# Expert tiles of a GNN and mixture-of-experts kernel: gathering each tile's rows by a table of nodes, in place of scattering all rows first

## The chip, the cores and the metric

The kernel runs on one core of a Trainium2 chip. The metric is the device time of one execution in microseconds (us), the median of several. The core has five engines with queues of their own: TensorE (PE, with its weight loads shown as PEld), VectorE (DVE), ScalarE (ACT), GpSimd (POOL) and SyncE (SP); DMAs are issued from the queues of SP, ACT and POOL.

## The reference

A graph of 3125 nodes with 256 features and 50000 edges passes through four residual blocks, each on the layer-normed features: two graph convolutions; a mixture of 8 experts; graph attention with 8 heads; and a feed-forward block on the top half of the nodes. The change lies in the second:

```python
gate_logits = x_flat @ Wg + bg + bias
topk_vals, topk_idx = jax.lax.top_k(gate_logits, 2)
topk_w = softmax(topk_vals)
combine = (one_hot(topk_idx, 8) * topk_w[..., None]).sum(axis=1)
h = relu(einsum('td,edh->teh', x_flat, W1) + b1)      # 256 -> 512
y = einsum('teh,ehd->ted', h, W2) + b2                # 512 -> 256
out = einsum('ted,te->td', y, combine)
```

Every node goes to its two best experts, with weights from a softmax over the two logits.

## The kernel before

Nodes are laid out in blocks of 128 (`P`), one node per partition. 3125 nodes fill `FULL` = 24 blocks and part of another; `BLOCKS` = 26 with one of padding. The program is a row of stages. Each is a `Block` in which every engine has its own instruction stream, and a barrier of all engines stands between two stages; `recycle()` (L99) adds two more barriers around clearing the semaphores. Inside a stage the order is written out by hand: an engine waits for a semaphore's count, and a DMA raises its semaphore by 16 when it has landed.

The stages around the change, in order:

1. The first convolution (L480 to L1005). SP stores the counted edges (`cg_d`) and, between them, zeros over all of `zs_d`, a DRAM table of 58 x 128 rows of 1 KB (L536 to L540).
2. The second convolution (L1191 to L1265), in which SP also loads all experts' weights (`moe_loads`), and the norm's statistics.
3. The gate projection (`project`, L1010, called at L1311). ACT norms a block, PE turns it and multiplies it with the 256 x 8 gate weights, DVE keeps the normed block in `Z` in SBUF and adds the biases. `project` has an option `stores` that lets SP store each finished block to DRAM, and wait at the end until all have landed; it isn't used here.
4. Picking (L1339 to L1424). POOL makes three iotas. DVE, each operation waiting for the one in front, finds the two best experts of each node; PE counts with two matmuls (`pr`, `pc`); DVE works out for every node and choice its *place*: nodes of one expert lie one behind the other, every expert starts a new tile of 128 places, and there are `MT` = 56 tiles at most. The result is `place_i` (L1408) and `expert_of`, the expert of every tile (L1413).
5. The scatter (L1427 to L1457). ACT copies a block of `Z` and its two places into one of five buffers; POOL sends two indirect DMAs per block, each writing 128 rows of 1 KB to their places in `zs_d`. There are 25 blocks, so 50 indirect DMAs, and POOL waits at the end until all have landed.
6. The expert stage (L1459 to L1609). For each of 56 tiles SP loads 128 consecutive rows of `zs_d` into one of two buffers `zin` (L1483); PE turns them (`turn_z`), ACT copies, PE multiplies with the tile's expert's first weights (`hidden`), DVE adds the bias, PE turns the result, ACT applies the relu, PE multiplies with the second weights (`result`), DVE adds the bias and POOL stores the tile to `y_d` (L1497). The load of tile n waits until tile n - 2 has been turned. PE's order is: turn tile 0, turn tile 1, `hidden(0)`, and then for each n `turn_h(n)`, `hidden(n + 1)`, `turn_z(n + 2)`, `result(n)`.
7. `recycle()`, and the stage in which POOL gathers each node's two result rows from `y_d` by `place_i` (L1712), 50 indirect DMAs, and the attention's projections follow.

Two kinds of one-hots elsewhere in the kernel are of use below. At L751 and L756 the first convolution compares bf16 numbers with keys that are stored twice, one beside the other, so that the innermost dimension of both operands has two adjacent elements. At L2132 the attention compares f32 lane numbers with a key that is repeated 128 times with a step of zero. At L2126 a `tensor_scalar` compares a bf16 row with one number per partition.

## Time and profile before

| | us |
|---|---|
| median of 3 runs | 1996.33 (1993.98 to 2000.67) |
| the profiled execution | 2007.63 |
| its span | 2006.0 |
| PE busy | 1601.2 (80% of the span) |
| DVE busy | 1279.7 (64%) |
| POOL busy | 754.1 (38%) |
| ACT busy | 664.3 (33%) |

The span is the time from the first to the last instruction of the profiled execution; the rest of its own time lies around it. Shares of busy time are averages over stages with different limits. "Idle before" a group is the idle time of its engine just in front of it, with what ended it. Engines with a q behind the name (SPq, PEq) are the sequencers that issue; issuing a DMA isn't counted as busy. A matmul's length in the profile includes its way through the array, so that matmuls overlap in the records.

### The profile page before, as it was taken

What the parts mean: (1) busy time and instruction counts of PE and PEld (TensorE: products, weight loads), DVE (VectorE), ACT (ScalarE), POOL (GpSimd) and SP (SyncE); (2) the same over time, 40 slices, a digit from 0 to 9 for tenths busy, and PEclk for the clock granted to TensorE, in tenths of its full rate; (3) what the DMA queues carried; (4) which work ended last, traced back from release to release, by engine and by line L of the source; (5) the groups of instructions that cost most, each with busy time, mean ns of one, the idle gap of its engine ahead of it and who ended that gap; (6) DMA issues with size and microseconds to landing.
All of it is one profiled execution on the core that took longest, in us unless ns stands there. A gap on an engine that the chain in (4) does not pass through costs nothing. (4 is left out here: it accounts for less than half of the span.)

```text
span 2006.0 us, 34693 instructions
## 1 busy us (share of the span) xinstructions
PE 1601.2 (80%) x8997; PEld 1147.9 (57%) x8998; DVE 1279.7 (64%) x2625; ACT 664.3 (33%) x1643; POOL 754.1 (38%) x798
## 2 busy tenths in 40 slices
PE   3499999699966059999396888888888888729997
PEld 2366777566636036666275555555555555517886
DVE  8787666512255012222496888998988898594982
ACT  3555555500004212222142233333233333546332
POOL 7300000011000721111543777777777773445100
PEclk9699999899985569999798799999999998879998
DMA  5346322145570212211355777777777773300001
GB/s 154 25 141 219 122 116 105 50 156 189 195 247 0 98 65 64 64 63 60 106 191 168 230 216 212 206 209 207 210 211 212 213 207 93 121 0 35 0 0 64
DMA packets 117353, 263.11 MB, mean 131 GB/s; under 512 B 23870, under 2 KB 67251, under 8 KB 116795
## 3 DMA queue, kind: packets, MB, share of 16 engines
q0 software_dynamic: 41856, 133.37, 23.1%
q1 hardware_dynamic: 66703, 119.51, 17.6%
q10 hardware_dynamic: 8652, 8.43, 1.4%
q8 instruction: 78, 1.28, 0.3%
q14 instruction: 64, 0.52, 0.1%
HBM read 198.15 MB, written 63.49 MB: 130 GB/s over the span
## 5 line engine op out<-in xcount | busy, mean ns | idle before, releaser
L1986 PE MATMUL a_pm<-a_msg,a_oh 128*128 128x264 f32 x832 | 294.5, 468 | 0.0
L2056 ACT ACTIVATE a_total<-a_pm x416 | 162.4, 390 | 369.5 <-PE a_pm L1986 334.1
L1929 POOL DMA_INDIRECT early<-kv_d,src_i x198 | 222.2, 1122 | 105.3 <-issue 58.8
L1963 PE MATMUL a_pq<-a_Q,a_oht 128*128 x1248 | 204.3, 298 | 44.7 <-DVE a_oht L2126 25.4
L1963 PEld LDWEIGHTS a_pq<-a_Q,a_oht 128*128 128x128 bf16 x1248 | 125.4, 102 | 133.9 <-issue 101.0
L313 PE MATMUL b_pc<-G,X 128*128 128x384 bf16 x925 | 196.4, 326 | 0.0
L584 ACT ACTIVATE X<-b_pb 128x400 bf16<-128x400 f32 x296 | 148.5, 504 | 116.4 <-PE b_pb L924 116.1
L756 DVE TENSOR_TENSOR early<-iota_k,slot_key 128x1600 bf16<-128x1600 bf16 x148 | 146.4, 989 | 55.1 <-PE b_pb L924 54.9
L924 PE MATMUL b_pb<-early,oh_b 128*128 128x200 bf16 x1184 | 156.0, 253 | 16.1 <-DVE early L756 11.2
L1929 POOL DMA_INDIRECT X<-kv_d,src_i x130 | 150.2, 1155 | 39.6 <-issue 39.6
L1986 PEld LDWEIGHTS a_pm<-a_msg,a_oh 128*128 128x128 f32 x832 | 139.0, 209 | 33.6 <-issue 10.2
L1585 DVE TENSOR_TENSOR m_hid<-m_ph,m_b 128x512 f32<-128x512 f32 x56 | 38.7, 692 | 174.4 <-PE m_ph L1514 174.4
L924 PEld LDWEIGHTS b_pb<-early,oh_b 128*128 x1184 | 109.9, 98 | 60.6 <-issue 26.4
L2117 DVE TENSOR_REDUCE a_L<-a_qk 128x16 f32<-128x512 f32 x208 | 139.6, 671 | 2.0
L313 PE MATMUL e_pc<-G3b,c_ring 128*128 128x384 bf16 x825 | 139.5, 326 | 0.0
L1203 POOL MEMSET X<- 128x512 f32 x1 | 0.5, 525 | 355.3 <-PE e_pc L313 355.3
L1984 PE MATMUL a_pm<-a_none,identb 128*128 128x4 bf16 x416 | 73.3, 176 | 53.4 <-issue 22.0
L1497 POOL DMA_DIRECT2D y_d<-m_y x56 | 30.4, 544 | 216.3 <-DVE m_y L1591 194.2
L313 PEld LDWEIGHTS e_pc<-G3b,c_ring 128*128 128x128 bf16 x825 | 80.8, 98 | 49.5
L1514 PE MATMUL m_ph<-m_w,m_zt 128*128 x224 | 108.8, 609 | 0.0
L1929 POOL DMA_INDIRECT late<-kv_d,src_i x88 | 97.0, 1102 | 26.8 <-issue 26.5
L1529 PE MATMUL m_py<-m_w,m_ht 128*128 x448 | 106.0, 380 | 0.8 <-ACT m_ht L1566 0.8
(407 smaller groups left out, 3071.8 us busy)
## 6 DMA issues: line engine op xcount, KB each, us to landing
cg_d<-X SPq DMA_DIRECT2D x33, 800.0 KB, 3.4
c_ring<-cg_d SPq DMA_DIRECT2D x33, 800.0 KB, 4.4
a_dlrow<-dlr_d SPq DMA_DIRECT2D x26, 512.0 KB, 5.9
m_w<-in_L_ffn_W SPq DMA_DIRECT2D x16, 512.0 KB, 9.3
zs_d<-zero SPq DMA_DIRECT2D x7, 1024.0 KB, 6.2
m_zin<-zs_d SPq DMA_DIRECT2D x56, 128.0 KB, 2.0
y_d<-m_y POOLq DMA_DIRECT2D x56, 128.0 KB, 2.0
kv_d<-a_kv SPq DMA_DIRECT2D x26, 260.0 KB, 2.3
```

The lines of the kernel that those rows point to most:

```text
L313: last = nc.tensor.matmul(pc[n % 2][:, 0:PARTS * HID], counts[:, a_, :], G3[:, a_, :], start=(a_ == 0), stop=(a_ == SB - 1))
L584: nc.scalar.activation(c_held[:, j % HELD, :, lo:lo + NPB * W].rearrange("p a (s w) -> p s a w", w=W), pb[n % 4][:, 0:NPB * KEYS].rearrang ...
L756: nc.vector.tensor_tensor(key_ring[:, u % 4, :, :].rearrange("p n (c d) -> p n c d", d=2), iota_k[:, :].rearrange("p (c d) -> p c d", d=2) ...
L924: last = nc.tensor.matmul(pb[n % 4][:, s * KEYS:(s + 1) * KEYS], oh_b[:, h * P:][:, bass.ds(at[k], P)], key_ring[:, u % 4, 2 * k + h, :], ...
L1514: last = nc.tensor.matmul(phid[k][:, :], zt[:, k, c, :], w1[:, bass.ds(at + c * EH, EH)], start=(c == 0), stop=(c == KC - 1))
L1529: last = nc.tensor.matmul(py[k][:, 0:D], ht[:, k, c, :], w2[:, bass.ds(at + c * D, D)], start=(c == 0), stop=(c == HC - 1))
L1929: pool.indirect_dma_start(kvr[g % KV // 2][:, g % 2, :], None, kv_d[:, :], bass.IndirectOffsetOnAxis(ap=src_i[:, g:g + 1], axis=0))\
L1963: done = nc.tensor.matmul(pq[p % PQ][:, k, :], oht[:, i % 2, 2 * j + k, :], q_rows[:, m * D:][:, bass.ds(where[k], D)], start=(k == 0 and ...
L1984: nc.tensor.matmul(pm[:, VW:][:, bass.ds(banks["ahead"][k % 8], 4)], identb[:, :], none[:, 0:4], start=True, stop=False, skip_group_check= ...
L1986: nc.tensor.matmul(pm[:, bass.ds(banks["at"][k % 8], VW)], oh[:, k, :], msg[:, s % MSGS, :], start=False, stop=False, skip_group_check=Tru ...
L2056: nc.scalar.activation(total[:, bass.ds(banks["to"][k % 8], VW)], pm[:, bass.ds(banks["of"][k % 8], VW)], ACT.Copy).then_inc(taken, 1)
L2117: nc.vector.tensor_reduce(L[:, i % 2, 2 * j:2 * j + 2, :], qk[:, p % 2, :, :].rearrange("p k (n d) -> p k n d", d=HD), AX.X, ALU.add)\
```

## The change

The zero fills of `zs_d`, the copy of `Z` into buffers and the 50 scatters are gone, and so is `zs_d`. Instead:

- The gate projection stores every normed block to a DRAM table `z_d` of 26 x 128 rows, from SP.
- Picking builds a table `node_at` of 128 x 56 integers: for each place of each tile, the node that lies there. A node's place is split into its lane (the lower 7 bits) and its tile (the rest). For each of 25 blocks and two choices DVE makes a one-hot of the lane (128 wide) and one of the tile (56 wide), and the latter twice: times the block number and times the lane number of the node. PE multiplies the two one-hots, 50 matmuls of 128 x 112 summed in one PSUM tile, in two portions (`CUTS`, blocks 0 to 11 and 12 to 24), and DVE joins the two halves to 128 x block + lane. A place that no node has gives node 0. One more iota on POOL and two casts on DVE prepare the numbers.
- In the expert stage POOL gathers the 128 rows of a tile from `z_d` by a column of `node_at`, under the same wait as the load had; the loop over tiles is unrolled. SP stores the results, and waits at the end for its stores.

```diff
@@ first convolution, SP
-                    if t < MT + 2 and j >= HELD:
-                        m = min(ZT, MT + 2 - t)
-                        sp.dma_start(zs_d.rearrange("(t p) f -> p t f", p=P)[:, t:t + m, :],
-                                     zero[:, :].unsqueeze(1).broadcast_to([P, m, D])).then_inc(moe_in, 16)
-                        t += m
@@ gate projection
-            project("gate", Z, KC, [(wg, EXP)], add_bg, 1, norm_of=X)
+            project("gate", Z, KC, [(wg, EXP)], add_bg, 1, norm_of=X, stores=((z_d, Z),))
@@ picking
+                PLACED = FULL + 1
+                CUTS = [0, PLACED // 2, PLACED]
+                pn = ph2.enter_context(nc.psum_tensor("m_pn", [P, 2, MT], F32))
+                    pool.iota(block_f[:, :], pattern=[[1, BLOCKS]], base=0, channel_multiplier=0,
+                              allow_small_or_imprecise_dtypes=True).then_inc(order_set, 1)
-                    dve.wait_ge(order_set, 3)
+                    dve.wait_ge(order_set, 4)
...
+                    link(nc.vector.tensor_copy(lane_b[:, :], lane[:, :]))
+                    link(nc.vector.tensor_copy(block_b[:, :], block_f[:, :]))
                     dve.wait_ge(gap_exp, 1)
...
+                    flat = place_i[:, :, :].rearrange("p b i -> p (b i)")
+                    link(nc.vector.tensor_scalar(part_i[:, 0, :], flat, P - 1, None, ALU.bitwise_and))
+                    link(nc.vector.tensor_scalar(part_i[:, 1, :], flat, 7, None, ALU.arith_shift_right))
+                    link(nc.vector.tensor_copy(part_b[:, :, :], part_i[:, :, :]))
+                    for lo, hi in zip(CUTS, CUTS[1:]):
+                        n = hi - lo
+                        some = slice(2 * lo, 2 * hi)
+                        nc.vector.tensor_tensor(oh_lane[:, some, :], lane_b[:, :].unsqueeze(1).broadcast_to([P, 2 * n, P]),
+                                                part_b[:, 0, some].unsqueeze(2).broadcast_to([P, 2 * n, P]), ALU.is_equal)\
+                            .then_inc(oh_set, 1)
+                        link(nc.vector.tensor_tensor(oh_tile[:, some, :],
+                                                     lane_b[:, 0:MT].unsqueeze(1).broadcast_to([P, 2 * n, MT]),
+                                                     part_b[:, 1, some].unsqueeze(2).broadcast_to([P, 2 * n, MT]), ALU.is_equal))
+                        nc.vector.tensor_tensor(by_tile[:, 0, some, :].rearrange("p (b i) t -> p b (i t)", i=2),
+                                                oh_tile[:, some, :].rearrange("p (b i) t -> p b (i t)", i=2),
+                                                block_b[:, lo:hi].unsqueeze(2).broadcast_to([P, n, 2 * MT]), ALU.mult)\
+                            .then_inc(oh_set, 1)
+                        nc.vector.tensor_scalar(by_tile[:, 1, some, :], oh_tile[:, some, :], number[:, 0:1], None, ALU.mult)\
+                            .then_inc(oh_set, 1)
...
+                    dve.wait_ge(nodes_set, 1)
+                    link(nc.vector.tensor_scalar(node_f[:, :], pn[:, 0, :], float(P), None, ALU.mult))
+                    link(nc.vector.tensor_tensor(node_f[:, :], node_f[:, :], pn[:, 1, :], ALU.add))
+                    link(nc.vector.tensor_copy(node_at[:, :], node_f[:, :]))
@@ picking, PE
+                    for n, (lo, hi) in enumerate(zip(CUTS, CUTS[1:])):
+                        pe.wait_ge(oh_set, 3 * (n + 1))
+                        for j in range(2 * lo, 2 * hi):
+                            last = nc.tensor.matmul(pn[:, :, :], oh_lane[:, j, :], by_tile[:, :, j, :], start=(j == 0),
+                                                    stop=(j == 2 * PLACED - 1))
+                    last.then_inc(nodes_set, 1)
@@ the scatter stage, L1427 to L1457, is removed
@@ expert stage
+                @block.gpsimd
+                def _(pool):
+                    for n in range(MT):
+                        wait_count(pool, z_turned, n - 1)
+                        pool.indirect_dma_start(zin[:, n % 2, :], None, z_d[:, :],
+                                                bass.IndirectOffsetOnAxis(ap=node_at[:, n:n + 1], axis=0)).then_inc(z_in[n % 2], 16)
                 @block.sync
                 def _(sp):
...
+                    with sp.Fori(0, MT // 2) as i:
                         for k in range(2):
+                            sp.wait_ge(y_ready, 2 * i + k + 1)
+                            sp.dma_start(tile_rows(y_d, 2 * i + k), y[:, k, :]).then_inc(y_out[k], 16)
                     for k in range(2):
-                        pool.wait_ge(y_out[k], 16 * (MT // 2))
+                        sp.wait_ge(y_out[k], 16 * (MT // 2))
```

## Rows read from the trace of the kernel before

**Rows 1.** The timeline (start, length, engine, line, operation) where picking ends.

```profile
651.23 0.18 DVE L1413 TENSOR_SCALAR m_expert_of<-m_passed 1x58 int32<-1x58 f32 x1
```

**Rows 2.** Groups by line in 636 to 722 us: busy us, mean ns, idle and releasers.

```profile
L1453 POOL DMA_INDIRECT zs_d<-o_stage,o_ix x50 | 48.3, 965 | 32.7 <-ACT o_stage L1441 17.8 <-issue 14.6 <-DMA zs_d<-o_stage,o_ix 0.3
```

**Rows 3.** The timeline from the last scatter to the first expert matmuls.

```profile
715.60 0.96 POOL L1453 DMA_INDIRECT zs_d<-o_stage,o_ix  x1 [0.31 <-DMA zs_d<-o_stage,o_ix]
722.65 3.29 SPq L1483 DMA_DIRECT2D m_zin<-zs_d  x3
...
725.26 0.29 PEld L1507 LDWEIGHTS m_pz<-ident,m_zin 128*128 128x128 f32 x2 [0.27 <-DMA m_zin<-zs_d]
...
725.96 1.22 PE L1514 MATMUL m_ph<-m_w,m_zt 128*128 x1
```

**Rows 4.** DMA issues of the run: count, KB each, median us from issue to landing.

```profile
m_zin<-zs_d SPq DMA_DIRECT2D x56, 128.0 KB, 2.0
y_d<-m_y POOLq DMA_DIRECT2D x56, 128.0 KB, 2.0
...
zs_d<-o_stage,o_ix POOLq DMA_INDIRECT x50, 2.4
```

**Rows 5.** Windows: length, busy us of five engines, PEclk, DMA share, GB/s.

```profile
718.00:722.60 4.60, 0.00 (x0) 0.00 (x0) 0.00 (x0) 0.00 (x0) 0.00 (x0) 0.50 0.00 0
740.87:945.93 205.06, 205.06 (x901) 142.05 (x900) 55.82 (x100) 49.08 (x100) 27.12 (x50) 1.00 0.20 64
965.00:969.80 4.80, 0.00 (x0) 0.00 (x0) 0.00 (x0) 0.00 (x0) 0.00 (x0) 0.68 0.00 0
```

**Rows 6.** Waits inside the expert stage, 740 to 950 us: total, times, longest.

```profile
POOL y_d L1497 <- DVE m_y L1591: 181.1, 51, 3.8
```

**Rows 7.** The timeline at the end of the expert stage.

```profile
961.64 0.42 DVE L1591 TENSOR_TENSOR m_y<-m_py,m_b 128x256 f32<-128x256 f32 x1 [2.75 <-PE m_py L1529]
962.80 0.54 POOL L1497 DMA_DIRECT2D y_d<-m_y  x1 [2.51 <-DVE m_y L1591]
```

**Rows 8.** The timeline at a boundary where POOL had long been idle.

```profile
1080.08 0.17 DVE L2244 MEMSET a_none<- 128x134 uint32 x1 [0.38 <-PEq L1645]
...
1080.64 0.95 POOL L1929 DMA_INDIRECT early<-kv_d,src_i  x1 [45.25 <-POOLq L1645]
```

**Rows 9.** The longest wait from 60 to 400 us, most of it the first convolution.

```profile
ACT X L584 <- PE b_pb L924: 116.1, 285, 1.3
```

**Rows 10.** The timeline from the gate projection's end into picking.

```profile
633.33 0.17 DVE L1309 TENSOR_TENSOR m_logit<-m_logit,m_bias 128x8 f32<-128x8 f32 x1
...
634.26 0.43 POOL L1343 IOTA m_spare<- 128x52 f32 x1
634.65 0.95 POOL L1345 IOTA m_tile_of<- 128x464 f32 x1
```

**Rows 11.** Tile i_ring, gathered from y_d: landing us, min, median and max.

```profile
DMA to landing us min/median/max: 2.7/2.9/5.2
```

**Rows 12.** Groups of the pick stage by form, 636 to 652 us.

```profile
L1383 DVE COPY m_counts<-m_pc 128x208 f32<-128x208 f32 x1 | 0.6, 568 | 0.8 <-PE m_pc L1424 0.8
...
L1407 DVE TENSOR_TENSOR m_place_f<-m_place_f,m_spare 128x52 f32<-128x52 f32 x1 | 0.2, 212 | 0.0
```

**Rows 13.** DVE's groups by form, over the whole run.

```profile
L756 DVE TENSOR_TENSOR early<-iota_k,slot_key 128x1600 bf16<-128x1600 bf16 x148 | 146.4, 989 | 55.1 <-PE b_pb L924 54.9
...
L2132 DVE TENSOR_TENSOR a_oh<-lane,dl 128x1024 f32<-128x1024 f32 x52 | 62.9, 1209 | 0.0
...
L751 DVE TENSOR_TENSOR oh_b<-iota_b,tile_b 128x1024 bf16<-128x1024 bf16 x49 | 33.7, 688 | 12.4 <-PE b_pb L924 12.0
...
L2126 DVE TENSOR_SCALAR a_oht<-a_dlrow,number 128x2048 bf16<-128x2048 bf16 x26 | 19.2, 740 | 1.6 <-DMA a_dlrow<-dlr_d 1.6
```

**Rows 14.** Windows over bf16 matmuls of 128 columns, at two clocks.

```profile
400.00:404.00 4.00, 4.00 (x44) 4.00 (x42) 0.00 (x0) 1.79 (x3) 0.00 (x0) 0.56 0.00 0
404.00:406.00 2.00, 1.68 (x27) 1.33 (x24) 0.00 (x0) 1.63 (x3) 0.00 (x0) 1.00 0.03 8
```

More of the change, by code:

```diff
@@ L188, in gnn_program @@
         assert HC * D == PART and (FULL + 1) % GROUP == 0
-        ZT = 8
-        ZERO_PARTS = -(-(MT + 2) // ZT)
-        zs_d = nc.dram_tensor("zs_d", [(MT + 2) * P, D], F32, kind="Internal").ap()
+        z_d = nc.dram_tensor("z_d", [NODES, D], F32, kind="Internal").ap()
         y_d = nc.dram_tensor("y_d", [(MT + 2) * P, D], F32, kind="Internal").ap()
@@ L529, in _ @@
                                  allow_slow_non_contiguous=True).then_inc(brk_out, 16)
-                t = 0
                 for j in range(STORED):
@@ L535, in _ @@
                         .then_inc(held_out[j % HELD], 16)
-                    if t < MT + 2 and j >= HELD:
-                        m = min(ZT, MT + 2 - t)
-                        sp.dma_start(zs_d.rearrange("(t p) f -> p t f", p=P)[:, t:t + m, :],
-                                     zero[:, :].unsqueeze(1).broadcast_to([P, m, D])).then_inc(moe_in, 16)
-                        t += m
-                assert t == MT + 2
                 sp.dma_start(y_d[MT * P:(MT + 2) * P, :].rearrange("(t p) f -> p t f", p=P),
@@ L545, in _ @@
                     sp.wait_ge(held_out[m], 16 * len(range(m, STORED, HELD)))
-                sp.wait_ge(moe_in, 16 * (ZERO_PARTS + 1))
+                sp.wait_ge(moe_in, 16)
                 sp.wait_ge(tables_out, TABLES_OUT)
@@ L1161, in gnn_program @@
             expert_of = sb("m_expert_of", [1, MT + 2], I32)
+            node_at = sb("m_node_at", [P, MT], I32)
             def moe_loads(sp):
@@ L1300, in _ @@
                 def _(sp):
-                    sp.wait_ge(moe_in, 16 * (6 + ZERO_PARTS + 2 * EXP))
+                    sp.wait_ge(moe_in, 16 * (6 + 2 * EXP))
             def add_bg(dve, b, po, chain, at):
@@ L1332, in gnn_program @@
                 passed = sb2("m_passed", [1, MT + 2])
+                PLACED = FULL + 1
+                CUTS = [0, PLACED // 2, PLACED]
+                lane_b = sb2("m_lane_b", [P, P], BF16)
+                block_f = sb2("m_block_f", [P, BLOCKS])
+                block_b = sb2("m_block_b", [P, BLOCKS], BF16)
+                part_i = sb2("m_part_i", [P, 2, BLOCKS * 2], I32)
+                part_b = sb2("m_part_b", [P, 2, BLOCKS * 2], BF16)
+                oh_lane = sb2("m_oh_lane", [P, PLACED * 2, P], BF16)
+                oh_tile = sb2("m_oh_tile", [P, PLACED * 2, MT], BF16)
+                by_tile = sb2("m_by_tile", [P, 2, PLACED * 2, MT], BF16)
+                node_f = sb2("m_node_f", [P, MT])
+                pn = ph2.enter_context(nc.psum_tensor("m_pn", [P, 2, MT], F32))
+                oh_set, nodes_set = sem("m_oh_set"), sem("m_nodes_set")
+                assert MT <= P and BLOCKS <= 256 and P <= 256
                 pr = ph2.enter_context(nc.psum_tensor("m_pr", [P, BLOCKS, EXP], F32))
@@ L1471, in gnn_program @@
                     sem(f"m_{n}") for n in ("z_turned", "zt_set", "h_set", "hid_set", "h_turned", "ht_set", "y_set", "y_ready"))
-                may_store = sem("m_may_store")
                 block = ph2.enter_context(nc.Block())
@@ L1477, in tile_rows @@
                     return t[bass.ds(n * P, P), :]
+                @block.gpsimd
[4 more added lines that the diff above has]
+                                                bass.IndirectOffsetOnAxis(ap=node_at[:, n:n + 1], axis=0)).then_inc(z_in[n % 2], 16)
                 @block.sync
                 def _(sp):
-                    def load(n, k, turns):
-                        wait_count(sp, z_turned, turns)
-                        sp.dma_start(zin[:, k, :], tile_rows(zs_d, n)).then_inc(z_in[k], 16)
-                    load(0, 0, 0)
-                    load(1, 1, 0)
-                    with sp.Fori(0, MT // 2 - 1) as i:
-                        for k in range(2):
-                            load(2 * i + k + 2, k, 2 * i + k + 1)
-                @block.gpsimd
-                def _(pool):
-                    with pool.Fori(0, MT // 2) as i:
-                        for k in range(2):
-                            pool.wait_ge(y_ready, 2 * i + k + 1)
-                            pool.sem_inc(may_store, 1)
-                            pool.dma_start(tile_rows(y_d, 2 * i + k), y[:, k, :]).then_inc(y_out[k], 16)
+                    with sp.Fori(0, MT // 2) as i:
+                        for k in range(2):
+                            sp.wait_ge(y_ready, 2 * i + k + 1)
+                            sp.dma_start(tile_rows(y_d, 2 * i + k), y[:, k, :]).then_inc(y_out[k], 16)
                     for k in range(2):
-                        pool.wait_ge(y_out[k], 16 * (MT // 2))
+                        sp.wait_ge(y_out[k], 16 * (MT // 2))
                 @block.tensor
```

28 lines of the change are left out of this document (removed).

## The prediction

> **What bounds the kernel now.** I read the page's queues first, then the stretch that the change touches in order of time, then the stretch's groups, the waits, and the windows. The chain of the page reaches back only to 1807 us and says nothing of this stretch, so I followed the stages. They are separated by barriers, so what a stage loses is lost to the whole.
>
> The pick stage (L1349 to L1424) ends with the DVE operation of L1413 at 651.41 us. The scatter stage follows [rows 1]. Its 50 scatters take 0.97 us each with 0.30 us of issue between them [rows 2]. The reader should see that POOL's issuing is the bound here: 48.3 us busy plus 14.6 us of issue, 62.9 of the 64 us from picking's end to the last scatter's start. That one starts at 715.60 [rows 3] and lands 2.4 us later [rows 4], at 718.0; then for 4.6 us no engine and no DMA engine works at all [rows 5], and only at 722.65 does SP issue the first load of an expert tile. The first hidden-layer matmul (L1514) starts at 725.96 [rows 3]. So 74.55 us lie between the end of picking and the first useful expert matmul.
>
> The expert stage itself is bound by PE: in 205.06 us, 50 tiles, PE is busy the whole time at full clock, 4.10 us a tile [rows 5]. In that stretch's waits nobody waits for a DMA, and the longest is POOL's for the DVE that makes the result to be stored [rows 6]. Its end is a second empty stretch: the last y store, issued by POOL at 962.80, lands 2.0 us later [rows 4, 7], and then 965.0 to 969.8 is empty [rows 5].
>
> Why these gaps? Where POOL had sent no DMA for 45 us before a boundary, DVE's next operation came 0.38 us after its last (its idle time in the row), and POOL's idle time of 45.25 us is that pause [rows 8]. Both gaps of over 4 us stand behind a POOL DMA that was among the last things in its stage. I take it that POOL closes its DMA queue at a stage's end, for about 4.65 - 0.38 = 4.3 us from landing to going on, and that this can be hidden if POOL's last DMA comes early.
>
> **The change, part by part.**
>
> *Removed: the scatter stage.* With it go the 74.55 us, of which the start of the expert stage has to be paid again (below).
>
> *Removed: the zero fills of zs_d.* SP issues them in the first convolution. The waits there are first of all ACT's for PE, 116.1 us, and none is for a store [rows 9]. I cost them at nothing; the cover is that convolution's PE and DVE work. Below nothing: 7.25 MB less traffic could speed neighbours, bound 0 to 1 us; I take 0.
>
> *Added: z_d stores in the gate projection.* 26 stores of 128 KB on SP, idle there. They go with the blocks, every 1.2 us, and delay nothing but the end: the last one can be issued only when the last logits are taken (633.50 us [rows 10]) and the stage waits for its landing. A 128 KB store lands in 2.0 us [rows 4]: +2.1 with the barrier waiting behind it. Bounds: 2.0 and 5.2 (the worst landing of a gather of that size [rows 11]).
>
> *Added: one iota on POOL.* DVE waits for the last iota (635.60) before it starts [rows 10]. The nearest is the one of 52 elements, 0.43: +0.4.
>
> *Added, hidden: the two casts lane_b and block_b*, some 0.4 us in place of the 0.8 us that DVE idles for m_pc [rows 12]. If they outgrow it, +0.2 at most.
>
> *Added: splitting the places*, two integer operations of 52 elements and a cast of 104. The nearest row is 0.21 for 52 elements [rows 12]; three with their gaps of 0.03: +0.7 (bounds 0.6 and 0.9).
>
> *Added: the one-hots.* Two halves of 12 and 13 blocks: two-input operations of 3072, 1344 and 1344 elements, then of 3328, 1456 and 1456, and a tensor_scalar of 1344 and of 1456. No row has this exact form: bf16 with one element repeated along the innermost dimension. Two families bound it. The f32 one-hot of L2132 repeats one element in the same way: 1024 elements in 1.209, and an f32 operation of 52 in 0.212 [rows 12, 13], so 1.03 ns an element plus 0.16. The bf16 one-hots of L751 and L756, whose keys are stored twice and read in pairs, take 0.688 for 1024 and 0.989 for 1600 [rows 13], 0.52 ns plus 0.15. The tensor_scalar is like L2126 (2048 in 0.740 [rows 13]): I take 0.55 and 0.60. At the first rate the halves are 3.31 + 2 x 1.54 + 0.55 = 6.9 and 3.57 + 2 x 1.65 + 0.60 = 7.5, together 14.4; at the second 4.0 + 4.3 = 8.3. I take 14.4, since L2132 is the row whose access pattern is the new operations' own; 8.3 stays as the low end.
>
> The Trainium skill (Vector Engine (DVE) Microarchitecture Reference, section Performance modes) says that an operation with two inputs handles two 16-bit values at a time only if every operand steps by one in its innermost dimension, and reports one element read 16 times as running at one value a cycle. By it the sum is 14.4; by the bf16 rows alone it would be 8.3. No row of this trace shows it for bf16, so the run will decide.
>
> *Added: 50 matmuls of 112 columns.* The 24 of the first half run while DVE makes the second. The 26 of the second start when DVE ends. With 128 columns, bf16, PE did 44 in 4.00 us at a mean clock of 0.56 and 27 in 1.68 us busy at full clock [rows 14]. After the pick stage, in which PE does next to nothing, it should be the lower of its two levels (1.2 and 2.4 GHz), about 0.10 each: 2.7 plus 0.2 to the end, 2.9 (1.6 at full clock). DVE meanwhile does L1410 to L1413, which took 1.5 before as well, so +1.4 (bounds 0.1 and 1.6).
>
> *Added: node_at*, three DVE operations behind the matmuls on 56 elements, two of them from PSUM: by 0.57 for 208 from PSUM and 0.21 for 52 from SBUF [rows 12] about 0.25 each, +0.8.
>
> These together are 2.1 + 0.4 + 0.7 + 14.4 + 1.4 + 0.8 = 19.8.
>
> *The start of the expert stage.* DVE's last operation to POOL's first indirect DMA: 0.94 at another boundary (1080.08 - 0.38 = 1079.70 to 1080.64 [rows 8]). The two first gathers go one behind the other, 1.27 apart [rows 2]. A gather of 128 rows of 1 KB lands in 2.9 [rows 11]. PE turns both tiles before the first matmul of L1514, which came 0.70 behind the second turn's start [rows 3]. Sum 0.94 + 1.27 + 2.9 + 0.70 = 5.8.
>
> Gain at the start: 74.55 - 5.8 - 19.8 = 48.9.
>
> *Moved: loads from SP to POOL, stores from POOL to SP.* Gather n is queued on POOL behind the wait for turn n - 2, nothing else is behind it, and it has two tiles, 8.2 us, for 0.96 + 2.9 - so 4 us to spare. y stores on SP wait only for y_ready and take 2.0 of 8.2 us. The steady 4.10 us a tile stays.
>
> *The end of the expert stage.* POOL's last gather is issued behind the turn of tile 53, four tiles before the end, about 945, its queue can close by 952, and the barrier then waits for SP's last store alone. The 4.3 us go, and SP should issue sooner than the 0.74 us that POOL took from m_y's end (962.06) to its store at 962.80 [rows 7]: 0.5 more. Gain 4.8 (bounds 0 and 5.2).
>
> **Sum.** 48.9 + 4.8 = 53.7 us. The profiled execution took 2007.63 us (span 2006.0, 1.6 around it), 11.3 above the median; its own time would become 1953.9. From the median: 1996.33 - 53.7 = 1942.6.
>
> **Rivals.**
> - *The one-hots run at the pairs' rate.* For: they are bf16. Against: the repeated element. 6.1 us less: 1936.5.
> - *POOL's close isn't hidden:* it is paid at the barrier whenever POOL used its queue in the stage, or SP's last store costs as much. For: both gaps stand in stages with POOL DMAs. Against: the boundary of [rows 8] is short, and POOL had sent 50 gathers in that stage. 1996.33 - 48.9 = 1947.4.
> - *The gathers pace the tiles.* A tile's gather may start only when the tile two in front has been turned, so the loop is issue, landing, turn. It decides from 8.2 us on. With the worst landing seen for such a gather, 5.2 [rows 11], it is 1.0 + 5.2 + 0.5 = 6.7 us, still under it. If rows repeated in a gather or y stores on the same DMA engines brought it to 12 us, 54 tiles would cost 1.9 us more each, 103 us: 1942.6 + 103 = 2046, slower than before. It is slower than before from 10.2 us on.
> - *The table is much dearer than its rows* (the one-hots at four times the f32 rate, or the matmuls queueing behind their loads), eating 50 us: about 1993, no change. Nothing in the rows speaks for it.
>
> **How the numbers follow.** Forecast 0.66; pairs' rate 0.14; close not hidden 0.13; gathers pace 0.04; table too dear 0.03. From 0.3%, 6 us, a measurement of this kernel tells a change. Faster: 0.66 + 0.14 + 0.13 = 0.93, plus half of the last case, 0.94; same 0.02; slower 0.04. The range takes the low end of the one-hots and of the matmuls (6.1 and 1.3 less) and the high ends of the close, a slow first landing (4.8 and 2.3 more), the stores' tail, and 3 us of the median's own spread: 1931 to 1955.
>
> **What would show it.** The first L1514 matmul should start near 677 us, the oh_lane operations take 3.3 and 3.6 us (1.8 and 1.9 by the rival), 26 matmuls stand between DVE's last one-hot and node_at, each tile still takes 4.10 us with no PE wait for m_zin, and no stretch of over 2 us is empty at the end of the expert stage. A PE idle time behind a gather in every tile, or an empty 4 us behind the last y store, would prove me wrong.

## The result, and the profile after the change

The changed kernel takes 1934.74 us (median of 4 runs, 1931.63 to 1942.16), the kernel before 1997.55 us (4 runs, 1993.98 to 2000.67). The ratio is 0.969, with a 95% interval of 0.966 to 0.972: faster by 62.8 us where 53.7 were forecast. The time lies inside the range of 1931 to 1955, 7.9 us under the 1942.6 that was forecast for it.

The profiled execution of the changed kernel took 1934.41 us, its span 1931.8. It lies on its median, while the profiled execution of before was 10 us above its own. So the two spans differ by 74.2 us, more than the kernels do. For this reason the kernel before was profiled once more (1996.21 us, span 1994.6). The lengths between the barriers of each stage, in us, read from the barriers' releases in the three traces (the norm's statistics, 21.2 to 21.3 in all three, and the clearing of semaphores between stages are left out):

| stage | before | before again | after |
|---|---|---|---|
| first convolution (with the zero fills) | 377.6 | 376.6 | 369.3 |
| second convolution | 196.4 | 196.1 | 194.8 |
| gate projection | 32.5 | 32.6 | 34.8 |
| picking (after: with the table of nodes) | 18.1 | 18.1 | 35.1 |
| scatter | 70.8 | 70.5 | - |
| experts | 247.2 | 245.0 | 242.1 |
| weighted sum of the experts' rows, attention's projections | 109.1 | 109.8 | 109.5 |
| attention | 638.0 | 632.2 | 630.8 |
| end of the attention block (division, skip, norm) | 87.1 | 83.6 | 86.2 |
| feed-forward on the top half of the nodes | 198.6 | 199.4 | 198.3 |

Three things are to be read from it. Gate to experts take 368.6 and 366.2 us before and 312.0 after: 56.6 and 54.2 less, against the forecast's 53.7. The first convolution is 7.3 to 8.3 us shorter, which was costed at nothing. And attention, whose code is untouched, took 638.0 and 632.2 us in two executions of one kernel. It is 7.2 us shorter in after than in the first profile of before, and 5.8 of such a difference can come from one execution to the next. The windows over that stage (length, busy us of PE, PEld, DVE, ACT, POOL, granted clock, DMA share, GB/s) in before, before again and after show no other work, only a clock that is a little higher in the shorter ones:

```profile
1079.90:1717.90 638.00, 532.13 (x2812) 347.75 (x2812) 550.61 (x1102) 188.35 (x573) 469.33 (x416) 0.91 0.69 199
```

```profile
1077.00:1709.20 632.20, 525.74 (x2812) 343.27 (x2812) 550.43 (x1102) 188.16 (x573) 466.33 (x416) 0.92 0.70 201
```

```profile
1013.60:1644.40 630.80, 524.20 (x2812) 343.01 (x2812) 550.34 (x1102) 188.65 (x573) 468.35 (x416) 0.92 0.71 201
```

Now the stretch that the change is about. The timeline of after (start, length, engine, line, operation), from the one-hots to the first expert products; it answers to [rows 1, 3]:

```profile
642.89 3.36 DVE L1427 TENSOR_TENSOR m_oh_lane<-m_lane_b,m_part_b 128x3072 bf16<-128x3072 bf16 x1
646.16 1.55 DVE L1430 TENSOR_TENSOR m_oh_tile<-m_lane_b,m_part_b 128x1344 bf16<-128x1344 bf16 x1
647.75 1.56 DVE L1433 TENSOR_TENSOR m_by_tile<-m_oh_tile,m_block_b 128x1344 bf16<-128x1344 bf16 x1
649.22 0.56 DVE L1437 TENSOR_SCALAR m_by_tile<-m_oh_tile,number 128x1344 bf16<-128x1344 bf16 x1
649.71 3.62 DVE L1427 TENSOR_TENSOR m_oh_lane<-m_lane_b,m_part_b 128x3328 bf16<-128x3328 bf16 x1
...
656.53 0.59 DVE L1437 TENSOR_SCALAR m_by_tile<-m_oh_tile,number 128x1456 bf16<-128x1456 bf16 x1
657.18 2.61 PE L1462 MATMUL m_pn<-m_by_tile,m_oh_lane 128*128 128x112 bf16 x26 [4.92 <-DVE m_by_tile L1437]
659.90 0.22 DVE L1445 TENSOR_SCALAR m_node_f<-m_pn 128x56 f32<-128x56 f32 x1 [1.35 <-PE m_pn L1462]
660.15 0.21 DVE L1446 TENSOR_TENSOR m_node_f<-m_node_f,m_pn 128x56 f32<-128x56 f32 x1
660.40 0.19 DVE L1447 CAST m_node_at<-m_node_f 128x56 int32<-128x56 f32 x1
661.80 1.07 POOL L1490 DMA_INDIRECT m_zin<-z_d,m_node_at  x1 [33.89 <-POOLq L1306]
663.17 0.96 POOL L1490 DMA_INDIRECT m_zin<-z_d,m_node_at  x1 [0.30 <-issue]
664.75 0.69 PE L1508 MATMUL m_pz<-ident,m_zin 128*128 128x128 f32 x2 [4.96 <-DMA m_zin<-z_d,m_node_at]
...
666.43 1.20 PE L1515 MATMUL m_ph<-m_w,m_zt 128*128 x1
```

The chain is the one forecast, link by link: one-hots, then 26 matmuls alone, then three small operations, then a gather and its landing. In the expert stage (the windows of after, columns as above) PE is as full as in [rows 5], 50 tiles in 205.00 us, and at the end only 2.2 us are left without work on an engine, in which SP's last store still lands (the DMA share is 0.18, where it was 0.00 before):

```profile
680.00:885.00 205.00, 205.00 (x901) 142.05 (x900) 55.66 (x101) 49.09 (x100) 47.37 (x50) 1.00 0.20 64
900.90:903.10 2.20, 0.00 (x0) 0.00 (x0) 0.00 (x0) 0.00 (x0) 0.00 (x0) 0.75 0.18 63
```

The last m_y of after, as in [rows 7], and what SP does next, behind the stage's barriers:

```profile
900.46 0.42 DVE L1592 TENSOR_TENSOR m_y<-m_py,m_b 128x256 f32<-128x256 f32 x1 [3.13 <-PE m_py L1530]
904.13 0.33 SPq L1683 DMA_DIRECT2D src_i<-srct_d  x1
```

From the end of the last m_y to the release of the barrier it is 7.7 us before (962.06 to 969.8) and 2.2 after (900.88 to 903.1). The traces also hold GpSimd's close of its queue itself, as an instruction named DRAIN that isn't counted as busy: in the kernel before it runs from 965.03 to 969.66 us, up to the barrier, and in the changed kernel from 882.95, beside the issue of the last gather, to 889.46. There 13.6 us still pass until the barrier: it is hidden.

What the first convolution shows. There PE's sequencer loads numbers from the table where_b in SBUF into its registers, 148 times, four numbers at a time (1x592 in all); each load says where the next eight matmuls into b_pb (L924 before, L915 after) find an operand. The instructions on where_b in 130 to 200 us (count, ns min, median and max), in before and in after:

```profile
L931 PEldq TENSOR_LOAD <-where_b x35: 330/658/1051, 131.2 to 199.3; - x35
```

```profile
L922 PEldq TENSOR_LOAD <-where_b x41: 330/335/781, 129.4 to 199.3; - x41
```

This is the stretch in which SP issues the eight fills, 7.25 MB in all (134.2 to 191.4 us); the reader sees the typical register load take twice as long there. Summed over all 148, it is 68.9 us before, 68.4 before again and 60.5 after: 8.4 and 7.9 us, and the stage differs by 8.3 and 7.3. PE is what bounds this stretch; without the fills it is busy all the time, and gets more done. The windows of before and after, columns as above:

```profile
134.00:192.00 58.00, 55.11 (x423) 37.94 (x421) 49.26 (x76) 28.53 (x57) 0.00 (x0) 1.00 0.65 229
```

```profile
134.00:192.00 58.00, 58.00 (x489) 45.08 (x488) 53.27 (x84) 33.06 (x66) 0.00 (x0) 1.00 0.30 122
```

The waits in 130 to 192 us of before say who pays (total, times, longest); after has no weight load that waits for issue:

```profile
ACT X L584 <- PE b_pb L924: 31.3, 62, 1.0
PEld b_pb L924 <- issue: 9.6, 19, 0.7
DVE oh_b L751 <- PE b_pb L924: 6.8, 17, 0.7
```

```profile
ACT X L575 <- PE b_pb L915: 26.6, 71, 0.7
DVE early L747 <- PE b_pb L915: 3.6, 5, 0.9
DVE oh_b L742 <- PE b_pb L915: 0.8, 2, 0.4
```

### The profile page after: what moved, and what is told of

The parts are those of the page before. It is cut to its first block and busy times, and to the rows that moved or that the text cites. A ratio compares the mean times of both kernels' runs of the same rounds, so it can differ in the third digit from the quotient of the medians.

```text
span 1931.8 us, 34510 instructions
## 1 busy us (share of the span) xinstructions
PE 1589.4 (82%) x9047; PEld 1146.7 (59%) x9048; DVE 1294.8 (67%) x2641; ACT 652.0 (34%) x1593; POOL 728.4 (38%) x749
## 5 line engine op out<-in xcount | busy, mean ns | idle before, releaser
L1987 PE MATMUL a_pm<-a_msg,a_oh 128*128 128x264 f32 x832 | 287.3, 460 | 0.1
L311 PE MATMUL b_pc<-G,X 128*128 128x384 bf16 x925 | 196.4, 326 | 0.0
L915 PE MATMUL b_pb<-early,oh_b 128*128 128x200 bf16 x1184 | 153.2, 253 | 13.2 <-DVE early L747 11.2
L915 PEld LDWEIGHTS b_pb<-early,oh_b 128*128 x1184 | 109.6, 98 | 50.8 <-issue 16.1
L1490 POOL DMA_INDIRECT m_zin<-z_d,m_node_at x56 | 53.2, 950 | 203.0 <-PE m_pz L1508 168.8
```

The source lines that it names most:

```text
L311: last = nc.tensor.matmul(pc[n % 2][:, 0:PARTS * HID], counts[:, a_, :], G3[:, a_, :], start=(a_ == 0), stop=(a_ == SB - 1))
L915: last = nc.tensor.matmul(pb[n % 4][:, s * KEYS:(s + 1) * KEYS], oh_b[:, h * P:][:, bass.ds(at[k], P)], key_ring[:, u % 4, 2 * k + h, :], ...
L1987: nc.tensor.matmul(pm[:, bass.ds(banks["at"][k % 8], VW)], oh[:, k, :], msg[:, s % MSGS, :], start=False, stop=False, skip_group_check=Tru ...
```

## The experiments

All times are medians; ratios are to the kernel before, run on the same chip. Their 95% intervals reach 3 to 7 us to either side, so smaller steps are read from the stages of the traces.

### Are the fills the 8 us?

**The fills back in the changed kernel.**

```diff
+        zs_d = nc.dram_tensor("zs_d", [(MT + 2) * P, D], F32, kind="Internal").ap()
...
                 for j in range(STORED):
                     ...
+                    if t < MT + 2 and j >= HELD:
+                        m = min(ZT, MT + 2 - t)
+                        sp.dma_start(zs_d.rearrange("(t p) f -> p t f", p=P)[:, t:t + m, :],
+                                     zero[:, :].unsqueeze(1).broadcast_to([P, m, D])).then_inc(moe_in, 16)
+                        t += m
```

> The changed kernel with the eight zero fills of a table put back where the kernel before has them (SyncE, behind a held store, in the first convolution); nothing reads that table. Theory: removing the fills is what shortened the first convolution by 8.3 us (377.6 to 369.3 between its barriers), because TensorE's register loads of the table where_b take up to 1.05 us beside the fills and 0.33 elsewhere. Then this kernel takes 1934.7 + 8 = 1943 us (1941 to 1944.5), ratio to before 0.973, its first convolution lasts 377 to 378 us, and the waits with TensorE's weight loads issuing late are back. Rival: the fills cost nothing, as the prediction had it, and the 8.3 us is how two profiled executions differ. Then 1934.7 us, ratio 0.969, and a first convolution of 369 to 370 us.

1941.69 us, ratio 0.972 (0.970 to 0.974): 7.0 us above the changed kernel. The two intervals touch (the changed kernel's is 0.966 to 0.972), so it is the stage that shows it: the first convolution takes 376.6 us, 7.3 more, its register loads 68.7 us in all. In the three profiles with the eight fills there it takes 376.6 to 377.6 us, in all ten without them 366.7 to 369.4. The waits are back, in 130 to 192 us:

```profile
PEld b_pb L925 <- issue: 8.8, 17, 0.7
```

**Each fill twice.**

```diff
+                        sp.dma_start(zs2_d.rearrange("(t p) f -> p t f", p=P)[:, t:t + m, :],
+                                     zero[:, :].unsqueeze(1).broadcast_to([P, m, D])).then_inc(moe_in, 16)
```

> The same with each fill issued twice, to two tables: 16 MB in place of 8. Theory (traffic of the fills slows the register loads): the loads are slow for about twice as long, so 8 us more than with eight fills, about 1951 us, ratio 0.977, and a first convolution of about 385 us; if the slow loads depend on there being a fill under way and the two of a pair run side by side in the same time, less than that, down to 1943 us. Rival (fills free): 1934.7 us and 369 to 370 us.

1947.14 us, ratio 0.974 (0.972 to 0.976), first convolution 382.9 us: 5.5 and 6.3 us more than with eight fills, where 8 were expected. The register loads take 75.4 us in all, 6.7 more. The price grows with the traffic, a little less than in proportion. The typical register load of this stretch is now three times as long:

```profile
L935 PEldq TENSOR_LOAD <-where_b x32: 331/976/1120, 130.0 to 198.9; - x32
```

**The fills in the second convolution**, in the changed kernel and in the kernel before (there with the old place left out):

```diff
+                            if 4 <= i < 4 + ZERO_PARTS:
+                                t = ZT * (i - 4)
+                                m = min(ZT, MT + 2 - t)
+                                sp.dma_start(zs_d.rearrange("(t p) f -> p t f", p=P)[:, t:t + m, :],
+                                             nothing[:, :].unsqueeze(1).broadcast_to([P, m, D])).then_inc(moe_in, 16)
```

> The changed kernel with the same eight fills issued in the second convolution, one behind each of eight ring loads, from a zeroed tile of its own; nothing reads the table. Theory: the fills cost time through TensorE's register loads, of which the second convolution has few, so the time is that of the changed kernel, 1934.7 us (to 1936.5). Rival: it is the 8 MB of traffic itself (the ring loads that the convolution needs, SBUF and DRAM shared with them), wherever they stand: then the second convolution is 8 us longer (194.8 to 203) and the time is 1943 us, or more, since its 800 KB ring loads come from DRAM in time to be used.

> The kernel before with its eight zero fills moved to the second convolution, everything else as it was. Theory (fills beside register loads cost 8 us, elsewhere nothing): 1997.5 - 8 = 1989.5 us (1988 to 1991.5), ratio 0.996, first convolution 369 to 371 us. Then the gain left to the rest of the change is 1989.5 - 1934.7 = 54.8 us, and the prediction had 53.7 for it. Rival (fills free): ratio 1.000, first convolution 377 to 378 us. If traffic costs the same anywhere: ratio 1.000 too, but with a first convolution of 369 and a second of 204.

The changed kernel with them takes 1935.53 us, ratio 0.970 (0.968 to 0.972), 0.8 us above the one without. The kernel before with its fills moved takes 1992.16 us, ratio 0.996 (0.995 to 0.998): 5.2 us faster by the medians and 7.6 by the ratio (0.9962), where 8 were expected. Its first convolution takes 368.1 us, with register loads of 60.7 us in all. So the same 7.25 MB is much cheaper in a stage in which PE loads no registers from a table. It isn't quite free: the second convolution takes 198.5 us with fills in the changed kernel (194.8 without) and 198.1 in the kernel before (196.4 and 196.1), and there the fills hold up the loads that it needs, as its waits in 430 to 520 us show; without the fills nobody waits for this tile there:

```profile
PEld e_pc L314 <- DMA c_ring<-cg_d: 2.8, 7, 0.6
PE e_pc L314 <- DMA c_ring<-cg_d: 1.3, 6, 0.4
```

Between the kernel before with moved fills and the changed kernel with fills in the same place lies the rest of the change: 1992.16 - 1935.53 = 56.6 us.

### What the one-hots cost

```diff
-                block_b = sb2("m_block_b", [P, BLOCKS], BF16)
-                part_b = sb2("m_part_b", [P, 2, BLOCKS * 2], BF16)
+                block_b = sb2("m_block_b", [P, BLOCKS, 2], BF16)
+                part_b = sb2("m_part_b", [P, 2, BLOCKS * 2, 2], BF16)
-                        nc.vector.tensor_tensor(oh_lane[:, some, :], lane_b[:, :].unsqueeze(1).broadcast_to([P, 2 * n, P]),
-                                                part_b[:, 0, some].unsqueeze(2).broadcast_to([P, 2 * n, P]), ALU.is_equal)\
+                        nc.vector.tensor_tensor(oh_lane[:, some, :].rearrange("p n (c d) -> p n c d", d=2),
+                                                two(lane_b[:, :], P), key(0, P), ALU.is_equal).then_inc(oh_set, 1)
...
```

> The changed kernel with the one-hots made from keys that are stored twice side by side, so that every operand of the six two-input operations steps by one innermost over two 16-bit values. The rival of the prediction (pairs' rate) said what this is worth: 8.3 us of one-hots in place of 14.4. In the changed kernel the six take 3.36 + 1.55 + 1.56 + 3.62 + 1.67 + 1.68 = 13.4 us. Theory: the rate is set by the repeated element, so halved to 7.0, with the end of the second portion's matmuls following: 6.4 us less, 1928.3 us, ratio 0.9655. This also follows the Trainium skill, Vector Engine (DVE) Microarchitecture Reference, section Performance modes. Rival: two-input operations of this shape run at one value a cycle whatever their steps (a compare, three-dimensional operands): 1934.7 us or a little above.

1927.01 us, ratio 0.965 (0.963 to 0.966). Picking takes 28.9 us, 6.2 less. In its timeline the same six operations take little more than half the time (1.76 + 0.85 + 0.86 + 1.88 + 0.91 + 0.92 = 7.2 us in place of 13.4); two of them:

```profile
643.26 1.76 DVE L1432 TENSOR_TENSOR m_oh_lane<-m_lane_b,m_part_b 128x3072 bf16<-128x3072 bf16 x1
644.94 0.85 DVE L1434 TENSOR_TENSOR m_oh_tile<-m_lane_b,m_part_b 128x1344 bf16<-128x1344 bf16 x1
```

So with the repeated element these two-input bf16 operations run at half the rate, and this forecast's low end was a layout away: with the two tensor_scalar the eight operations take the 8.3 us that the rival expected by itself, once each key is stored twice.

### The end of the gate projection

```diff
-                        sp.wait_ge(stored, 16 * BLOCKS * len(stores))
+                        if phase != "gate":
+                            sp.wait_ge(stored, 16 * BLOCKS * len(stores))
...
-                    dve.wait_ge(order_set, 4)
+                    dve.wait_ge(order_set, 3)
...
+                    dve.wait_ge(order_set, 4)
                     link(nc.vector.tensor_copy(block_b[:, :], block_f[:, :]))
...
+                    pool.wait_ge(moe_stored, 16 * BLOCKS)
                     for n in range(MT):
```

> The changed kernel with the wait for the last store of z_d taken from the end of the gate projection and put before GpSimd's first gather, 27 us later, and VectorE waiting for the fourth iota only where it is used. Theory: the gate projection ends on that store, so 2.1 us (34.8 to 32.7) and 0.4 us at the start of picking are saved: 1932.2 us, ratio 0.968. Rival: the barrier waits for SyncE's outstanding store anyway, or something else is as late: 1934.7 us.

1932.24 us, ratio 0.967 (0.965 to 0.968), which the runs don't tell from the changed kernel. That it is the time expected is luck. The gate projection is 1.3 us shorter (33.5) where 2.1 were expected: the barrier now waits for SP, whose issue of the last store ends at 623.28 us, 0.7 behind DVE's last operation. Picking is 0.1 shorter (35.0) where 0.4 were expected. And the expert stage is 1.5 us longer (243.6). In the windows over that stage's first 19 us, of the changed kernel and of this one, the seventh number is TensorE's granted clock:

```profile
661.00:680.00 19.00, 13.80 (x49) 8.13 (x50) 2.85 (x5) 2.73 (x6) 5.81 (x6) 0.77 0.16 46
```

```profile
658.30:677.30 19.00, 13.49 (x37) 7.12 (x38) 1.83 (x4) 2.35 (x5) 4.84 (x5) 0.62 0.14 41
```

TensorE had done little ahead of both and started at the lower of its two levels; here it stayed there longer, 37 matmuls in place of 49. The clock rose 3.5 us behind the first hidden-layer matmul in the changed kernel and 8.6 behind it here, and from that matmul to the last m_y it is 234.5 and 236.0 us. The 1.3 us gained at the gate were given back within the stage. Why the clock rose later by more than the stage began earlier stays open.

### The close of GpSimd's queue

```diff
                 def _(pool):
+                    def store(n):
+                        pool.wait_ge(y_ready, n + 1)
+                        pool.dma_start(y_d[n * P:(n + 1) * P, :], y[:, n % 2, :]).then_inc(y_out[n % 2], 16)
                     for n in range(MT):
                         ...
+                        if n >= 3:
+                            store(n - 3)
```

> The changed kernel with the tiles' results stored from GpSimd, each behind the gather of a tile three on, so that GpSimd's last transfer is again the last of the stage. Theory: GpSimd closes its queue for 4 to 5 us behind its last transfer, hidden behind two tiles of products in the changed kernel; here it is open again: the stage ends 4 to 6 us later (from the last m_y 7 to 8 us in place of 2.2), 1940 us, ratio 0.971 (the prediction's case in which the close is not hidden). Rival: the end of the stage before was long for the transfers alone (GpSimd's issue and landing of 2.0 us against 1.7), then 1 us: 1935.7 us.

1942.83 us, ratio 0.973 (0.971 to 0.975): 8.1 us above the changed kernel, and the stage is 9.3 us longer (251.4), more than either theory. A stretch of the windows behind the landing of the last store is quite empty, as in [rows 5], only longer:

```profile
902.00:910.50 8.50, 0.00 (x0) 0.00 (x0) 0.00 (x0) 0.00 (x0) 0.00 (x0) 0.58 0.00 0
```

GpSimd's close (the DRAIN) starts 0.2 us behind the landing and takes 9.22 us. In the kernel before it took 4.15 us behind the 50 scatters and 4.63 behind the 56 stores. Here GpSimd had issued 112 transfers. All three are 0.083 us for each transfer of the block. The close behind the 34 transfers of GpSimd's first block fits too, 2.84 us in 13 profiles and 2.85 in one, although the last of them had been issued 11 us earlier. The rule was put to the test by one transfer more in the changed kernel:

```diff
+                    pool.wait_ge(y_ready, MT)
+                    pool.dma_start(spare_d[:, :], y[:, 1, :]).then_inc(spare_out, 16)
+                    pool.wait_ge(spare_out, 16)
```

> The changed kernel, in which GpSimd issues one transfer more behind its 56 gathers: it waits for the last tile's m_y and stores it to a tensor that nothing reads. GpSimd's close behind the landing of its last transfer took 4.15 us after 50 transfers and 4.63 after 56 in the kernel before, and 9.22 after 112 with all stores on GpSimd: 0.083 us for each transfer of the block. Theory (each transfer of the block costs 0.083 at the close, whenever it ran): 57 x 0.083 = 4.7 us, so the expert stage ends 2.0 + 4.7 + 0.5 = 7.5 us or so after the last m_y in place of 2.2: stage 242.1 + 5.5 = 247.6 us, time 1940 us. Rival (the close pays for what was issued lately, and gathers long landed cost nothing): it takes under 1 us, stage 243 to 244 us, time 1936 us.

The close took 4.72 us (57 x 0.083 = 4.73), and the stage 247.3 us, 5.2 more, where 5.5 were expected. One late transfer opens the price of all the earlier ones. The time is 1937.38 us, ratio 0.970 (0.967 to 0.973), 2.6 us above the changed kernel, where 5.3 were expected: these four runs spread over 7 us, and attention in the profiled one took 626.1. By the times alone neither theory would be shown; the close and the stage decide. The empty stretch is there again:

```profile
903.00:907.00 4.00, 0.00 (x0) 0.00 (x0) 0.00 (x0) 0.00 (x0) 0.00 (x0) 0.50 0.00 0
```

### When the gathers pace the tiles

```diff
+                        wait_count(pool, extra_in[n % 2], 16 * 2 * (n // 2))
+                        for again in range(2):
+                            pool.indirect_dma_start(zextra[:, n % 2, again, :], None, z_d[:, :],
+                                                    bass.IndirectOffsetOnAxis(ap=node_at[:, n:n + 1], axis=0)).then_inc(extra_in[n % 2], 16)
                         pool.indirect_dma_start(zin[:, n % 2, :], None, z_d[:, :],
```

> The changed kernel with two more gathers of the same rows ahead of each tile's own, to a tile that nothing reads. It prices the rival 'the gathers pace the tiles'. A gather costs GpSimd some 1.25 us from one to the next, three 3.75 us against 4.10 us of a tile; from the release of the buffer to the landing of the tile's own rows it takes 2.5 + 2.9 = 5.4 us of a loop of 8.2. Theory: hidden but for the first tile, whose rows come 2.5 us later: 1937.2 us, ratio 0.970. Rival: gathers at this rate land much later than 2.9 us (their queue is shared), and tiles wait: each 0.5 us of wait is 27 us, so 1960 us or more.

> The same with three more gathers a tile: four take GpSimd 5.0 us against 4.10 us of a tile. Theory: GpSimd's issuing paces the tiles, 0.9 us x 54 = 49 us and 3.75 us for the first: 1987 us, ratio 0.995, about the kernel before. Rival: issues overlap (the 0.95 us that a gather's instruction takes is all that counts, 3.8 us for four): then 1938.5 us.

With two extra gathers 1940.73 us, ratio 0.972 (0.969 to 0.975); the expert stage takes 249.2 us, 7.1 more, where 2.5 were expected. The first tile's own gather is issued 2.6 us later, as said, and some of the others land late (the landings of m_zin are 2.7 to 7.1 us, median 2.8): PE's weight loads wait at six places, in the changed kernel at two, both at the stage's start. With three extra gathers 1992.45 us, ratio 0.997 (0.996 to 0.999), and 302.1 us of the stage, 60.0 more where 52.7 were expected. The waits of PE's weight loads for the gathered tile (total, times; a tile's view), with two extra gathers and then with three (the line's last number is the longest):

```profile
  PEld m_pz L1517: 15.1, 6
```

```profile
PEld m_pz L1517 <- DMA m_zin<-z_d,m_node_at: 86.7, 51, 8.9
```

The border lies where GpSimd's issuing passes the tile's 4.10 us: at three gathers a tile (3.75 us) all but six tiles are covered, at four 51 of 56 wait, and from tile to tile it takes 5.0 us, four times the 1.25 from gather to gather. The loop of 8.2 us through landing and turn, from which the forecast's rival decided, was not what gave way. The close doesn't follow the 0.083 us here: 4.96 us behind 168 gathers and 1.51 behind 224, with GpSimd waiting for the extra gathers to land between. The rule has another limit in attention, where 416 gathers go before the close: 9.21 us from the end of the last to the end of the close in all 14 profiles, no more than behind 112. What it depends on in such stages stays open.

### The kernel before once more

> The kernel before once more, for a second profile of it. Its first profiled execution took 2007.6 us, 10 above its median, and its attention stage, whose code the change does not touch, 638.0 us against 625.6 to 632.4 in the profiles of the changed kernel and its variants. Theory (executions differ there by how often TensorE's granted clock drops, in before as well as after): another value, anywhere from 626 to 638 us, and a time between 1991 and 2005. Rival (the change makes attention 7 us faster by some way that the profiles do not name): 638 us again.

1996.21 us, attention 632.2 us. The same kernel's attention differs by 5.8 us from one execution to the next, as the first theory has it, and its length goes roughly with the time that TensorE spends at the lower of its two levels in that stage: 118.9 us in the first profile, 104.6 in this one, 102.4 in the changed kernel. The rival isn't excluded by it. The kernel before has 638.0 and 632.2 us, and with its fills moved 637.9; the changed kernel and its ten variants have 625.6 to 632.4. Three profiles on one side are few, but they lie at the upper end, so a few us of the gain may come from attention. The terms that were shown one by one, 7.0 for the fills, 49.4 ahead of the expert products and 5.5 behind them, make 61.9 of the 62.8 us; the interval of the ratio, 55 to 68 us, leaves room for either.

### A version that beats both

> One-hots from doubled keys and the late wait together, on the changed kernel. The two stand on the same path one after the other, so their gains add: 6.4 + 2.1 + 0.4 = 8.9 us, 1925.8 us, ratio 0.964. Rival: with the one-hots shorter something else that ran beside them is late (the second portion's matmuls, GpSimd's start): only 6 us, 1929 us.

1924.83 us (5 runs, 1919.58 to 1927.37), ratio 0.963 (0.961 to 0.965): 9.9 us under the changed kernel. By its stages, the gate projection gives 1.3 and picking 6.3 us, and the expert stage takes 1.4 back, as with the late wait alone. 1925.8 were expected. Nearly all that can be assigned is the pairs' 6.2 us; the intervals of this version and of the pairs alone meet, so the late wait is not shown to be worth having.

## Why the prediction was right, and where not

**The mis-sized term: the zero fills, costed at nothing, bound 0 to 1 us.** They cost 7.0 us by the medians of the run that puts them back, and 7.3 to 8.3 by the stages of the first three profiles. The forecast looked in the waits of the first convolution for someone waiting for a store, found nobody, and called the traffic covered by PE and DVE work [rows 9]. The cost came another way: PE loads registers from a table in SBUF on its own instruction stream, one load ahead of every eight products, and these loads got longer. What the fills and the loads share on the chip isn't shown. The view shows no wait for a DMA then, only "issue" in front of weight loads, and ACT and DVE waiting for a late PE. That PE was itself the bound of that stretch made each longer read a loss. With this term the forecast would have been 53.7 + 7.0 = 60.7 us against 62.8 measured.

That the time still lies in the range is in part luck. The range's low end was made of faster one-hots (6.1) and faster matmuls (1.3), and neither came; it covered a gain of 7 us that the prediction had bounded at 1. Read by the time alone, 1934.74 us even lies nearer to the pairs' rival (1936.5) than to the forecast (1942.6). Only the lengths of the operations tell the two apart.

**The rest came out as worked out.** From the start of the gate projection to the first hidden-layer matmul it was 124.8 us before and 75.3 after, 49.4 less against 48.9. (That matmul started at 666.4 us and not near 677, as all stages lie earlier by what the convolutions gained.) By terms, forecast and measured:
- the stores' tail 2.1: the gate projection is 2.3 longer;
- the iota 0.4: 0.1. It took 0.18 us; from GpSimd's first iota to DVE's first operation it was 1.84 us before (633.80 to 635.64) and 1.96 after (625.98 to 627.94);
- splitting the places 0.7: 0.19 + 0.19 + 0.21 us with gaps, 0.7;
- the one-hots 14.4: 3.36 + 1.55 + 1.56 + 0.56 and 3.62 + 1.67 + 1.68 + 0.59, 14.6. The Trainium skill (Vector Engine (DVE) Microarchitecture Reference, section Performance modes) reports one element read 16 times as an input of a two-input operation with 2-byte operands as running at one value a cycle. The traces agree for elements repeated 56 to 128 times: 3.36 us with the repeated element, 1.76 with stored pairs;
- the second portion of matmuls 1.4: 2.61 us for 26, 0.10 each, at the lower clock, as taken; DVE stands idle for 1.35 us;
- node_at 0.8: 0.69 us from 659.90 to 660.59;
- the start of the expert stage 5.8: from 660.59 to 666.43, 5.8.

**The end of the expert stage:** 4.8 forecast, 5.5 measured (7.7 to 2.2; the 2.2 are a little more than the empty 2 us that the prediction allowed). Here two runs show the cause, beside the close in the traces of both kernels: one transfer put behind the gathers brings 5.2 us back, all stores on GpSimd 9.3. The rival of a close that isn't hidden is false for the changed kernel, and its price was right only for some 56 transfers. Between its ends the stage didn't change with the kernel: from the first hidden-layer matmul to the last m_y it took 236.1 and 233.8 us in the two profiles of before and 234.5 after, and the clock rose 8.6, 2.9 and 3.5 us behind that matmul.

**The pairs' rate** and **the table too dear** are false as forecasts: the one-hots took 14.6 us, not 8.3 and not 50. **The gathers pace the tiles** is false at one gather a tile, where PE never waits for m_zin in the steady part, and true from four. It lacked the nearer condition: GpSimd's issue time per tile against 4.10 us decides before the landing does.

## What to carry to other kernels

Ask of a removed or added bulk transfer not only who waits for it, but which engine reads registers or small tables from SBUF in its time; if that engine is the bound, each read is longer, and the profile shows it as issue. Where GpSimd must send transfers, let its last one come early in its block: the close behind it is then free, and one late transfer brings back the price of all. And before a difference between two profiles is explained, compare the stages that the change doesn't touch, and profile the kernel before more than once: here even three profiles left a few us open. A time that falls inside the range doesn't show that the sum was right; go through its terms.

## What the runs showed of the hardware that was not expected

- A load of four numbers from the table where_b in SBUF into registers of TensorE's sequencer took 0.33 us (median). Beside fills of 1 MB from SBUF the median was 0.66 us, with two fills at a time 0.98, and the longest 1.12.
- GpSimd's close of its queue took 0.083 us for each transfer it had issued in the block: 2.84 us for 34, 4.15 for 50, 4.63 for 56, 4.72 for 57, 9.22 for 112. With 168 and 224 gathers, among which it had waited for landings, it took 4.96 and 1.51, and behind attention's 416 gathers 9.21.
- Three gathers of 128 rows for each tile of 4.10 us are hidden almost wholly, and four are not: 5.0 us a tile.
- The time of attention, whose code is the same in all, ran from 625.6 to 638.0 us over all 14 profiles. TensorE was at the lower of its two levels for 85.3 us of it in the shortest, 118.9 in the longest and 122.2 in the one of 637.9.
